# Linear attention and routed experts on one core: the attention step in a new order, with 64-row matmuls in two runs

## Chip, cores, metric

The kernel runs on one core of one Trainium2 chip. The metric is the device time of one execution in microseconds (us); the median of several runs counts. Engines are named as in the profile: PE (TensorE, matmuls), PEld (its weight loads), DVE (VectorE), ACT (ScalarE), POOL (GpSimd), SP (SyncE, which issues DMAs).

## The reference

Four sequences of 1024 tokens of width 128, all float32. Each token goes through a modulated layer norm, causal linear attention with 16 heads of 64 features, a second modulated layer norm, and 8 experts of which each token takes 2.

```python
mod = (_silu(L0_c) @ L0_wmod).reshape(L0_c.shape[0], 6, 1, -1)
sa, ca, ga, sb, cb, gb = (mod[:, 0], mod[:, 1], mod[:, 2], mod[:, 3], mod[:, 4], mod[:, 5])
...
h = _layernorm(x, axis=-1) * (1 + ca) + sa
x = x + ga * _L0_attn_ref(h, L0_attn_omega, L0_attn_wq, L0_attn_wk, L0_attn_wv, L0_attn_wo, L0_attn_bo)
h = _layernorm(x, axis=-1) * (1 + cb) + sb
x = x + gb * _L0_ffn_ref(h, L0_ffn_wg, L0_ffn_w1, L0_ffn_b1, L0_ffn_w2, L0_ffn_b2)
...
proj = jnp.einsum('bhnd,md->bhnm', x, omega)
norm = 0.5 * jnp.sum(x * x, axis=-1, keepdims=True)
return jnp.exp(proj - norm) / math.sqrt(M)
...
phi_q = _phi(q, omega)
phi_k = _phi(k, omega)
kv = jnp.einsum('bhnm,bhnd->bhnmd', phi_k, v)
kv_cumsum = jnp.cumsum(kv, axis=2)
k_cumsum = jnp.cumsum(phi_k, axis=2)
out = jnp.einsum('bhnm,bhnmd->bhnd', phi_q, kv_cumsum)
z = 1.0 / (jnp.einsum('bhnm,bhnm->bhn', phi_q, k_cumsum) + 1e-06)
...
scores = jax.nn.softmax(logits, axis=-1)
gvals, gidx = jax.lax.top_k(scores, K)
...
h = jax.nn.gelu(jnp.einsum('ecd,edh->ech', disp, w1) + b1[:, None, :], approximate=False)
y = jnp.einsum('ech,ehd->ecd', h, w2) + b2[:, None, :]
```

## The kernel before

There are two stages, each a block of five instruction streams (one an engine) with semaphores between them. The order of the work on each engine is the order in which its function `step` is written; nothing reorders it.

**Attention** takes the 4096 tokens in 32 chunks of 128 (NCH, 8 a sequence), one step each, as a pipeline over chunks. In step c TensorE projects chunk c+1, and does the attention of chunk c and the output of chunk c−1. Line numbers are those of the profile:

- `project` (L281 to L283): q, k, their random features pq and pk, and v, each of 1024 columns in two halves (q0, q1, ...). A half is three matmuls of 128x512 (high by high, high by low, low by high part) in one PSUM bank. h in two parts, h_hi and h_lo, comes from ScalarE (`shift_scale`, L640 and L643) and GpSimd (`low`). For k, pk and v the second half takes its 128 tokens shifted by 64, so h is kept with 64 of its 128 columns repeated (128x192); for that xn is transposed on TensorE twice (L601 whole, L602 its first 64 rows).
- Features: VectorE sums squares per head (`sum_squares`, L754) from ScalarE's squares (L621), subtracts (`exponent`, L762), ScalarE takes exp (`exps`, L632). `features_T` (L297) transposes phi_q and phi_k, in halves tq0, tk0, tq1, tk1, which ScalarE copies out (L708).
- The causal attention has half chunks of 64 keys, and all its matmuls are 64x64 tiles, four at a time in the array: `score` (L317) of keys by queries, `attend_state` (L339) on the running state, `attend` (L355) on the masked scores, `state_gain` (L373), what the chunk adds to the state. Each exists for g = 0 and g = 1, eight heads (four pairs) each. VectorE masks the scores (`mask`, L854, four operations of 128x256), adds to the state (`state_add`, L888 and L892) and normalises (`normalise`, L864 to L872).
- `attended_T` (L385) transposes the result, ScalarE copies it (L732), `add_heads` (L510) multiplies by wo.
- Routing of earlier chunks: `routing_T` (L494), `routing_logits` (L498), `routing_rank` (L503, L504) on TensorE, choice and slots on VectorE, gate weights and scatter on GpSimd.

TensorE's step before is: q; routing_T; attend_state(1) of chunk c−1; tq0, tk0; attend(1) of c−1; logits; k; tq1, tk1; attended_T; rank; pq; score(0); add_heads; state_gain(0); pk; the transposes of xn; score(1), attend_state(0), state_gain(1), attend(0); v. `TURNS` names for each PSUM bank who uses it in turn, and `project` waits until the user before has been copied out.

`apart` (L79) is an increment of a semaphore that nobody reads, put between two waits of an engine, or between a wait and an operation.

**Experts.** 16 groups of 512 rows: TensorE transposes the rows (L1333 and L1337), multiplies by w1 (L1348 to L1350), ScalarE applies gelu (L1376), TensorE multiplies by w2 (`down`, L1321), and rows are scattered to y_rows. Before the first group come WARM = 30 transposes of the identity (L1352). At the end each token's two rows are read back in 8 passes: their sum (VectorE L1484, or TensorE L1359 in passes 3, 5, 7, `BY_PE`), the gate (VectorE L1486), and the addition to x (VectorE L1490, or GpSimd L1307 in passes 1, 3, 5, `BY_POOL`).

## Time and profile before

| | |
|---|---|
| median of 3 runs | 787.6 us (786.71 to 789.45) |
| the profiled execution | 787.39 us |
| its span, first to last instruction | 785.7 us, mean granted clock 0.981 |
| PE busy | 729.9 us (93%) |
| DVE busy | 549.1 us (70%) |
| ACT busy | 391.4 us (50%) |
| POOL busy | 338.5 us (43%) |
| attention steps | about 31 to 613 us |
| experts | about 635 to 753 us, then the passes over the result |

All rows here come from the profiled execution, whose time is its own; the median is beside it for the comparison of runs. A start in a row is in us from the start of the span. A PE row's duration is that of the record, with its way through the array; what a matmul costs is the distance from one start to the next.

### The profile page before, as it was taken

To read this page: it belongs to the slowest core of one execution; us is meant where nothing else is said; L and a number is where in the kernel's file an instruction comes from. 1 tells how busy PE (TensorE), PEld (TensorE's weight loads), DVE (VectorE), ACT (ScalarE), POOL (GpSimd) and SP (SyncE) were. 2 spreads that over 40 slices of the span, in tenths; PEclk is the share of its full clock that TensorE was granted. 3 is DMA by queue.
4 is the path that set the end of the run, shared out by engine and by line. 5 is a ranking of instruction groups with operands and counts; after the bars stand their busy time and mean duration, and the time that the engine had idled before them with its cause. 6 is when DMAs were issued, how large, how long until landed. Compare 5 with 4: busy or idle time off the path is not lost. (4 is left out here: it accounts for less than half of the span.)

```text
span 785.7 us, 28433 instructions
## 1 busy us (share of the span) xinstructions
PE 729.9 (93%) x11429; PEld 608.1 (77%) x11429; DVE 549.1 (70%) x1745; ACT 391.4 (50%) x740; POOL 338.5 (43%) x633
## 2 busy tenths in 40 slices
PE   7999999999999999999999999999998779999933
PEld 6777888788888788887878887887876669999921
DVE  6677777777777777777777777777765536565527
ACT  4655555555555555555555555555553124444310
POOL 3003444444444444444444444444444513555552
PEclk9999999999999999999999999999999999999976
DMA  9872000000000000000000000000000044454128
GB/s 257 339 272 110 10 9 10 10 13 12 10 10 10 9 11 10 9 9 10 10 10 9 14 13 10 9 10 9 10 9 10 15 131 143 149 171 137 51 96 265
DMA packets 32713, 47.33 MB, mean 60 GB/s; under 512 B 4132, under 2 KB 20168, under 8 KB 32584
## 3 DMA queue, kind: packets, MB, share of 16 engines
q1 hardware_dynamic: 23296, 32.62, 12.5%
q0 software_dynamic: 4096, 8.42, 3.3%
q10 hardware_dynamic: 5192, 4.47, 1.8%
q8 instruction: 93, 1.52, 0.8%
q14 instruction: 36, 0.29, 0.1%
HBM read 22.21 MB, written 23.36 MB: 58 GB/s over the span
## 5 line engine op out<-in xcount | busy, mean ns | idle before, releaser
L1076 POOL TENSOR_TENSOR both<-prob 128x1 f32<-128x1 f32 x32 | 6.0, 188 | 196.8 <-ACT prob L737 196.8
L1298 POOL DMA_INDIRECT y_rows<-y_sb,row_id x64 | 62.7, 980 | 63.9 <-DVE y_sb L1445 47.8
L1094 POOL DMA_INDIRECT dispatched<-h_cur,slot x64 | 67.5, 1055 | 20.7 <-issue 19.8
L1376 ACT ACTIVATE hidden<-bank,b_col 128x512 f32<-128x512 f32 x64 | 44.0, 688 | 57.5 <-PE bank L1350 54.8
L640 ACT ACTIVATE h_full<-bank,sa_col,ca_col 128x192 f32<-128x192 f32 x32 | 16.4, 512 | 101.5 <-PE bank L602 99.5
L510 PE MATMUL bank<-woT,attT 128*128 128x128 f32 x512 | 65.5, 281 | 0.3 <-ACT attT L732 0.3
L754 DVE TENSOR_REDUCE norm_q<-square_q 128x16 f32<-128x1024 f32 x32 | 39.0, 1220 | 36.9 <-ACT square_q L621 36.9
L510 PEld LDWEIGHTS bank<-woT,attT 128*128 128x128 f32 x512 | 59.6, 191 | 2.4 <-issue 0.4
L1321 PE MATMUL bank<-w_sb,hidden 128*128 128x128 f32 x512 | 59.7, 275 | 0.9 <-issue 0.9
L1321 PEld LDWEIGHTS bank<-w_sb,hidden 128*128 128x128 f32 x512 | 58.4, 192 | 1.3 <-issue 1.3
L708 ACT ACTIVATE phiT_k<-bank 128x512 f32<-128x512 f32 x64 | 38.2, 597 | 42.4 <-PE bank L297 42.4
L762 DVE SCALAR_TENSOR_TENSOR expo_q<-norm_q,bank 128x512 f32<-128x512 f32 x64 | 43.8, 687 | 19.2 <-PE bank L283 18.9
L854 DVE TENSOR_TENSOR scores<-bank,within 128x256 f32<-128x256 f32 x128 | 53.5, 418 | 1.7 <-PE bank L317 1.7
L145 POOL TENSOR_TENSOR rs<-var,power 128x1 f32<-128x1 f32 x64 | 35.5, 555 | 39.4 <-DVE var L140 39.4
L373 PE MATMUL bank<-v_sb,phi_k 64*64 64x65 f32 x1920 | 44.3, 223 | 6.7 <-issue 4.5
L872 DVE TENSOR_TENSOR att<-bank,rden 128x256 f32<-128x256 f32 x128 | 48.3, 419 | 2.2
L632 ACT ACTIVATE phi_q<-expo_q 128x1024 f32<-128x1024 f32 x32 | 33.8, 1057 | 31.6 <-DVE expo_q L762 31.6
L632 ACT ACTIVATE phi_k<-expo_k 128x1024 f32<-128x1024 f32 x32 | 33.9, 1059 | 29.7 <-issue 22.1
L317 PEld LDWEIGHTS bank<-phiT_q,phiT_k 64*64 64x64 f32 x2048 | 35.7, 134 | 14.7 <-issue 12.7
L373 PEld LDWEIGHTS bank<-v_sb,phi_k 64*64 64x64 f32 x1920 | 36.5, 134 | 13.6 <-issue 9.9
L651 ACT COPY v_sb<-bank 128x512 f32<-128x512 f32 x64 | 37.5, 587 | 18.6 <-PE bank L283 15.0
L355 PE MATMUL bank<-v_sb,scores 64*64 64x65 f32 x2048 | 45.0, 223 | 1.4 <-issue 1.4
(238 smaller groups left out, 2093.1 us busy)
## 6 DMA issues: line engine op xcount, KB each, us to landing
dispatched<-blank SPq DMA_DIRECT2D x16, 524.0 KB, 3.0
region<-dispatched SPq DMA_DIRECT2D x30, 262.0 KB, 3.0
y_rows<-blank SPq DMA_DIRECT2D x8, 512.0 KB, 4.4
w_nat<-in_L_ffn_w_dram SPq DMA_DIRECT2D x8, 256.0 KB, 3.5
y_got<-y_rows SPq DMA_DIRECT2D x8, 256.0 KB, 6.9
y_got<-y_rows ACTq DMA_DIRECT2D x8, 256.0 KB, 7.8
out_dram<-x_sb SPq DMA_DIRECT2D x8, 256.0 KB, 2.3
w_sb<-in_L_ffn_w_dram ACTq DMA_DIRECT2D x6, 256.0 KB, 3.3
```

The lines of the kernel that those rows point to most:

```text
L355: mm = pe.matmul(out(i, z, side), scores[keys, (2 * g + z) * 4 + i, :], v_sb[par][keys, 8 * z + 4 * g + i, :], start=(j == 0 and side == 0 ...
L373: mm = pe.matmul(psum[bank][half_rows(z), i * VW:(i + 1) * VW], phi["k"][par][toks, h * M:(h + 1) * M], v_sb[par][toks, 8 * z + 4 * g + i, :],
L510: mm = pe.matmul(psum[7][:, 0:D], attT[:, t, :], woT[:, t, :], start=(t == 0), stop=(t == NP - 1))
L632: act.activation(phi[k][nxt][:], expo[k][:], ACT.Exp).then_inc(sem(f"phi_{k}_ready"), 1)
L754: dve.tensor_reduce(norm[k][:], square[k][:].rearrange("p (h d) -> p h d", d=DH), AX, ALU.add).then_inc(sem(f"norm_{k}_ready"), 1)
L762: dve.scalar_tensor_tensor(out=expo[k][:].rearrange("p (t z m) -> p z t m", z=2, m=M)[:, half], in0=norm[k][:, half * 8:half * 8 + 8].unsq ...
L854: dve.tensor_tensor(scores[:, g * 4:g * 4 + 4, :], psum[BANK[f"a{g}"]][:, 0:4 * HALF].rearrange("p (h t) -> p h t", t=HALF), within[:], AL ...
L872: dve.tensor_tensor(heads[:, z], o[:, :, 0:DH], rden[g][:, z, :].unsqueeze(2).to_broadcast([P, 4, DH]), ALU.mult)\
L1094: pool.indirect_dma_start(out=dispatched[:, :], in_=h2_cur[par][:], in_offset=None, out_offset=bass.IndirectOffsetOnAxis(ap=slot[par][:, k ...
L1298: pool.indirect_dma_start(out=y_rows[:, :], out_offset=bass.IndirectOffsetOnAxis(ap=row_id[par][:, t:t + 1].bitcast(U32), axis=0), in_=y_s ...
L1321: mm = pe.matmul(psum[bank][:, t * D:(t + 1) * D], hidden[par][:, k, t * P:(t + 1) * P], w2_sb[w][:, k, :], start=(k == 0), stop=(k == KH ...
L1376: act.activation(hidden[par][:, k, :], psum[2 + k][:], ACT.Gelu, bias=b1_col[:, bass.ds(e * KH + k, 1)]).then_inc(sem(f"hid{k}_out"), 1)
```

## The change

The attention step of TensorE is written in another order. q; tq0, tk0; k; tq1, tk1; then a first run of 64-row matmuls: attend_state(1) of chunk c−1, score(0), attend(1) of chunk c−1, score(1), state_gain(0); then v; routing_T; pq; logits; the transpose of xn, once; attended_T; a second run: attend_state(0), state_gain(1), attend(0); then pk0, rank, pk1, add_heads. So the half g = 1 of a chunk is attended a step later in both kernels, but now with its state's part and the scores of the next chunk in one run. The other engines' steps follow that order. The banks are shared in another way; the scores of both halves lie in one bank for each z, and phiT_q is kept twice. The masks are two operations of 128x512 instead of four of 128x256. h_full and h_hi are 128x256, read from a bank's 128 columns twice. All `apart` are gone. The opening projects v before the last weights and pq and pk after. Among the experts WARM is 40, 12 more transposes stand between the two pairs of the first rows (BETWEEN), 158 behind the last `down` (CLOSING), and VectorE adds all passes to x (`BY_POOL` is gone).

```diff
-        def apart(eng):
-            eng.sem_inc(sem("wait_passed"), 1)
...
-                TURNS = {0: ["q0", "k0", "pq0", "pk0", "v0"], 1: ["q1", "k1", "pq1", "pk1", "v1"],
-                         2: ["tk0", "tk1", "a0", "a2"], 3: ["tq0", "tq1", "a1", "late0", "a3", "late1"],
-                         4: ["attT0", "o0", "o2"], 5: ["attT1", "o1", "o3"],
-                         6: ["early0", "early1"], 7: ["h2T", "lg", "rank", "wo", "hT"]}
+                TURNS = {0: ["q0", "k0", "v0", "pq0", "pk0"], 1: ["q1", "k1", "v1", "pq1", "pk1"],
+                         2: ["tk0", "tk1", "a0", "attT0"], 3: ["tq0", "tq1", "a1", "attT1"],
+                         4: ["o0", "o2", "h2T", "lg"], 5: ["o1", "o3"],
+                         6: ["late0", "hT", "late1", "rank"], 7: ["early0", "early1", "wo"]}
...
                             if kind[:-1] == "q":
-                                pe.wait_ge(sem(f"v{kind[-1]}_out"), times(c + 1))
+                                pe.wait_ge(sem(f"pk{kind[-1]}_out"), times(c + 1))
...
-                            pe.wait_ge(sem(f"gain{1 - g}_out"), c + g)
-                            if j < CPB - 1:
-                                pe.wait_ge(sem(f"a{2 * g + 1}_out"), c + 1)
-                            apart(pe)
+                            if g == 0:
+                                pe.wait_ge(sem("v0_out"), c + 1)
+                                pe.wait_ge(sem("v1_out"), c + 1)
...
+                            else:
+                                pe.wait_ge(sem("gain0_out"), c + 1)
+                                if live(c, 2):
+                                    pe.wait_ge(sem("hT_out"), c + 3)
...
+                            features_T("tq1", c, par)
+                            features_T("tk1", c, par)
+                            if tail:
+                                attend_state(1, c - 1, nxt, (j - 1) % CPB)
+                            score(0, c, par)
+                            if tail:
+                                attend(1, c - 1, nxt, (j - 1) % CPB)
+                            score(1, c, par)
+                            state_gain(0, c, par, j)
+                            if front:
+                                project("v0", c, nxt)
+                                project("v1", c, nxt)
...
-                            act.activation(h_full[:], psum[7][:, 0:P + HALF], ACT.Identity, bias=sa_col[:, own], scale=ca_col[:, own])
...
+                            rows = psum[7 if c < 0 else BANK["hT"]][:, 0:P].unsqueeze(1).to_broadcast([P, 2, P])
+                            act.activation(h_full[:], rows, ACT.Identity, bias=sa_col[:, own], scale=ca_col[:, own])
...
+                            def mask(z):
+                                dve.wait_ge(sem(f"a{z}_in"), c + 1)
+                                dve.tensor_tensor(scores[:].rearrange("p (g y i) t -> p y g (i t)", g=2, y=2)[:, z],
+                                                  psum[BANK[f"a{z}"]][:].rearrange("p (g x) -> p g x", g=2),
+                                                  within[:].rearrange("p i t -> p (i t)").unsqueeze(1).to_broadcast([P, 2, 4 * HALF]),
+                                                  ALU.mult).then_inc(sem(f"a{z}_out"), 1)
...
-                WARM = 30
+                WARM = 40
+                BETWEEN = 12
+                CLOSING = 158
-                BY_POOL = (1, 3, 5)
...
+                                for i in range(BETWEEN):
+                                    pe.transpose(psum[5][:, 0:P], ident[:], ident[:])
...
+                        for i in range(CLOSING):
+                            pe.transpose(psum[5][:, 0:P], ident[:], ident[:])
...
-                            if i not in BY_POOL:
-                                dve.tensor_tensor(x_pass(i), x_pass(i), y0, ALU.add).then_inc(sem("out_ready"), 1)
+                            dve.tensor_tensor(x_pass(i), x_pass(i), y0, ALU.add).then_inc(sem("out_ready"), 1)
```

First place: TensorE, in a step in the middle of the attention stage. Before, from the last pq matmul to the first pk matmul:

```order
L283 MATMUL bank<-wpq_hi,h_lo 128x512
L317 MATMUL bank<-phiT_q,phiT_k 64x64 x16
L510 MATMUL bank<-woT,attT 128x128 x8
L373 MATMUL bank<-v_sb,phi_k 64x65 x16
L281 MATMUL bank<-wpk_hi,h_hi 128x512
```

Score(0) and state_gain(0) stood each alone between 128-row work. After, from the end of attend_state(1) to the first v matmul (L308 is score, L346 attend, L373 state_gain, L277 project):

```order
L330 MATMUL bank<-mid,phiT_q 64x65 x2
L308 MATMUL bank<-phiT_q,phiT_k 64x64 x16
L346 MATMUL bank<-v_sb,scores 64x65 x16
L308 MATMUL bank<-phiT_q,phiT_k 64x64 x16
L373 MATMUL bank<-v_sb,phi_k 64x65 x16
L277 MATMUL bank<-wv_hi,h_hi 128x512
```

They stand now side by side, with attend_state(1) ahead of them, and v behind instead of pk. Second place: ScalarE in the first half of a step, before (L621 squares, L708 copies of the transposed features, L716 and L721 routing):

```order
L621 ACTIVATE square_q<-bank 128x512 x2
L716 COPY h2T<-bank 128x128
L708 ACTIVATE phiT_k<-bank 128x512
L721 COPY lg_now<-bank 128x8
L708 ACTIVATE phiT_q<-bank 128x512
L621 ACTIVATE square_k<-bank 128x512 x2
L708 ACTIVATE phiT_k<-bank 128x512
L708 ACTIVATE phiT_q<-bank 128x512
```

And after (L612 squares, L696 copies, L639 the copies of v, L701 and L703 routing):

```order
L612 ACTIVATE square_q<-bank 128x512 x2
L696 ACTIVATE phiT_q<-bank 128x512
L696 ACTIVATE phiT_k<-bank 128x512
L612 ACTIVATE square_k<-bank 128x512 x2
L696 ACTIVATE phiT_q<-bank 128x512
L696 ACTIVATE phiT_k<-bank 128x512
L639 COPY v_sb<-bank 128x8x64 x2
L701 COPY h2T<-bank 128x128
L703 COPY lg_now<-bank 128x8
```

The copy of tk1, the last of the four, follows two squares and the copy of tq1 as before, but score(0) now comes sooner behind the transposes; v's copies moved up from the end of the step.

## Rows read from the trace of the kernel before

**Rows 1.** Busy time by engine, 90 to 190 us, a window: length, busy (instructions), clock, DMA.

```profile
90.00:190.00 100.00, 98.86 (x1803) 81.14 (x1805) 76.62 (x252) 55.22 (x109) 46.02 (x96) 1.00 0.03 9
```

**Rows 2.** Timeline of PE, first q matmul of steps 1 and 30: start, duration.

```profile
46.62 0.47 PE L281 MATMUL bank<-wq_hi,h_hi 128*128 128x512 f32 x1
...
578.63 0.47 PE L281 MATMUL bank<-wq_hi,h_hi 128*128 128x512 f32 x1
```

**Rows 3.** Timeline of PE within one step.

```profile
302.07 0.40 PE L283 MATMUL bank<-wv_hi,h_lo 128*128 128x512 f32 x1
302.54 0.47 PE L281 MATMUL bank<-wq_hi,h_hi 128*128 128x512 f32 x1
...
311.22 0.40 PE L283 MATMUL bank<-wpq_hi,h_lo 128*128 128x512 f32 x1
311.54 0.69 PE L317 MATMUL bank<-phiT_q,phiT_k 64*64 64x64 f32 x32
...
314.15 0.68 PE L373 MATMUL bank<-v_sb,phi_k 64*64 64x65 f32 x16
314.76 0.50 PE L281 MATMUL bank<-wpk_hi,h_hi 128*128 128x512 f32 x1
315.10 0.40 PE L282 MATMUL bank<-wpk_lo,h_hi 128*128 128x512 f32 x1
...
316.46 0.27 PE L602 MATMUL bank<-ident,xn 64*128 64x64 f32 x1
316.66 0.69 PE L317 MATMUL bank<-phiT_q,phiT_k 64*64 64x64 f32 x32
...
317.64 0.63 PE L373 MATMUL bank<-v_sb,phi_k 64*64 64x65 f32 x16
318.15 0.70 PE L355 MATMUL bank<-v_sb,scores 64*64 64x65 f32 x32
```

**Rows 4.** Timeline of PE one step later, the end of attend_state and state_gain.

```profile
335.19 0.63 PE L339 MATMUL bank<-mid,phiT_q 64*64 64x65 f32 x16
335.98 0.70 PE L373 MATMUL bank<-v_sb,phi_k 64*64 64x65 f32 x32 [0.16 <-issue]
```

**Rows 5.** Timeline of ACT in the same step: two squares, one pass of h.

```profile
307.76 1.22 ACT L621 ACTIVATE square_k<-bank 128x512 f32<-128x512 f32 x2 [0.18 <-PE bank L283]
...
316.87 0.51 ACT L640 ACTIVATE h_full<-bank,sa_col,ca_col 128x192 f32<-128x192 f32 x1 [3.34 <-PE bank L602]
```

**Rows 6.** Groups of DVE by line, 90 to 590 us: count, busy, mean ns, idle.

```profile
L854 DVE TENSOR_TENSOR scores<-bank,within 128x256 f32<-128x256 f32 x109 | 45.6, 418 | 0.0
```

**Rows 7.** Timeline of PE in the opening.

```profile
19.82 0.50 PE L281 MATMUL bank<-wpq_hi,h_hi 128*128 128x512 f32 x1 [0.25 <-ACT square_k L621]
```

**Rows 8.** Timeline of DVE in the opening.

```profile
20.93 0.68 DVE L771 TENSOR_TENSOR wv_lo<-bank,wv_hi 128x512 fp32r<-128x512 f32 x1
```

**Rows 9.** Timeline of PE from the end of attention to the first rows.

```profile
628.34 5.44 PE L489 MATMUL bank<-ident 128*128 128x128 f32 x48
...
635.55 3.46 PE L1352 MATMUL bank<-ident 128*128 128x128 f32 x30 [1.77 <-PEq L264]
...
639.97 0.44 PE L1337 MATMUL bank<-ident,rows 128*128 128x128 f32 x2 [0.47 <-DVE rows L1398]
```

**Rows 10.** Timeline of PE at the end: last down projection, pair sums.

```profile
751.81 1.95 PE L1321 MATMUL bank<-w_sb,hidden 128*128 128x128 f32 x16
770.31 7.09 PE L1359 MATMUL bank<-y_got,ident 128*128 128x512 f32 x12 [16.55 <-DMA y_got<-y_rows]
```

**Rows 11.** Timeline of DVE at the end.

```profile
774.00 0.69 DVE L1486 TENSOR_TENSOR y_got<-bank,gb_b 128x512 f32<-128x512 f32 x1 [1.90 <-PE bank L1359]
...
775.45 1.64 DVE L1486 TENSOR_TENSOR y_got<-y_got,gb_b 128x512 f32<-128x512 f32 x1
...
782.18 0.69 DVE L1490 TENSOR_TENSOR x_sb<-x_sb,y_got 128x512 f32<-128x512 f32 x1
```

**Rows 12.** Busy time by engine in 2 us at the end, a window; clock after the engines.

```profile
770.00:772.00 2.00, 1.69 (x2) 0.83 (x3) 1.97 (x2) 0.00 (x0) 0.82 (x1) 0.50 1.05 369
```

More of the change, by code:

```diff
@@ L325, in attend_state @@
                         def attend_state(g, c, par, j):
-                            for z in range(2):
-                                if g == 0:
-                                    pe.wait_ge(sem(f"attT{z}_out"), c)
-                                else:
+                            if g == 0:
+                                if c >= 2:
+                                    pe.wait_ge(sem("lg_out"), c - 1)
+                            else:
+                                for z in range(2):
                                     pe.wait_ge(sem(f"o{z}_out"), c + 1)
                             pe.wait_ge(sem(f"gain{g}_out"), c + 1)
-                            apart(pe)
                             for i in range(4):
@@ L549, in step @@
                                 project("q1", c, nxt)
[L550 to L562 removed]
+                            if c == 0:
+                                pe.wait_ge(sem("mod_used"), 4)
+                            features_T("tq0", c, par)
+                            features_T("tk0", c, par)
                             if front:
@@ L565, in step @@
                                 project("k1", c, nxt)
-                            if back:
-                                features_T("tq1", c, par)
-                                features_T("tk1", c, par)
+                            features_T("tq1", c, par)
[10 more added lines that the diff above has]
+                                project("v1", c, nxt)
+                            if last:
+                                routing_T(c, par)
+                            if front:
+                                project("pq0", c, nxt)
+                                project("pq1", c, nxt)
+                            if last:
+                                routing_logits(c)
+                            if live(c, 2):
+                                pe.wait_ge(sem("gain0_out"), c + 1)
+                                pe.wait_ge(sem("xn_ready"), c + 3)
+                                pe.transpose(psum[BANK["hT"]][:, 0:P], xn[par][:], ident[:]).then_inc(sem("hT_in"), 1)
                             if tail:
@@ L571, in step @@
                                 attended_T(1, c)
+                            if c == 0:
+                                pe.wait_ge(sem("woT_ready"), 2)
+                            attend_state(0, c, par, j)
+                            state_gain(1, c, par, j)
+                            attend(0, c, par, j)
+                            if front:
+                                project("pk0", c, nxt)
                             if last:
@@ new lines, in step @@
+                            if live(c, 3):
+                                first_moments(dve, c + 3)
+                            if front:
+                                sum_squares("k", c)
+                            if tail:
+                                normalise(1, c - 1)
+                            if back:
+                                state_add(0)
+                                mask(0)
+                                mask(1)
+                            if front:
+                                exponent("q", 0, c)
+                                exponent("q", 1, c)
@@ new lines, in step @@
+                            if live(c, 3):
+                                first_norm(dve, c + 3, nxt)
+                            if last and c != NCH:
+                                choose()
+                            if back:
+                                state_add(1)
+                            if front:
+                                exponent("k", 0, c)
+                            if last and c != NCH:
+                                find_places()
+                            if front:
+                                exponent("k", 1, c)
@@ new lines, in step @@
+                            if back:
+                                normalise(0, c)
+                            if tail:
+                                dve.wait_ge(sem("x2_ready"), times(c - 1))
+                                dve.wait_ge(sem("wo_in"), c)
+                                dve.tensor_tensor(upd[0][:], psum[BANK["wo"]][:, 0:D], bo_b[:], ALU.add).then_inc(sem("wo_out"), 1)
+                            if last and c != NCH:
+                                find_slots()
+                            if c == NCH:
+                                last_norm(c)
+                            elif c == NCH + 1:
@@ L996, in step @@
                                 moments(dve, "ln2", x2_now[:], st2, mv2, var2, c)
-                            if front:
-                                exponent("k", 0, c)
-                            if back:
-                                mask(3)
-                            if front:
-                                exponent("k", 1, c)
-                            if last and not (isinstance(c, int) and c == NCH):
-                                find_slots()
-                            if back:
-                                mask(2)
-                                state_add(1)
-                                normalise(0, c)
-                            if live(c, 3):
-                                first_norm(dve, c + 3, nxt)
                         opening()
```

304 lines of the change are left out of this document (104 added, 200 removed).

## The prediction, made before the changed kernel ran

> **What bounds the kernel now.** I read the windows first: between 90 and 190 us TensorE is busy 98.86 us of 100 at a granted clock of 1.00, VectorE 76.62, ScalarE 55.22 and GpSimd 46.02 [rows 1]. So in the attention stage, three quarters of the span, TensorE's own order of work is the time, and a microsecond goes only where TensorE's step gets shorter. Next, its timeline for the period of a step: the first q matmul starts at 46.62 for step 1 and at 578.63 for step 30 [rows 2], 29 steps of 18.345 us. Then one step in the same view, row by row [rows 3], for where TensorE pays without doing work. Three places show:
>
> - **A change between 128-row and 64-row matmuls.** Within a run of 64-row groups, one group follows the next by 0.51 us (317.64 to 318.15). A group between 128-row work takes 0.61 (314.15 to 314.76); the f32r matmul ahead of one keeps its place 0.32 instead of 0.23 (311.22 to 311.54), and the first behind takes 0.34 (314.76 to 315.10). The extras are 0.10, 0.09 and 0.11: a run of its own costs some 0.30 to 0.34, and 0.40 where the group ahead of a switch is at its longest. I take 0.34.
> - **The q projection behind v.** From the last v matmul to the first q matmul 0.47 passes where 0.23 would do [rows 3]: q's bank still waits for ScalarE's copy of v. That is 0.24 a step.
> - **state_gain(1) behind the masks.** It follows attend_state by 0.79 at 335.19 [rows 4], against 0.51 in a run: 0.3, in most steps.
>
> **The change, part by part.**
>
> *Runs.* Before, a step has five 64-row runs (attend_state, attend, score, state_gain, and the group of four at its end); after, two. Three fewer at 0.34 give −1.02. The 64-row transpose of xn also goes: 0.20 (316.46 to 316.66) [rows 3]. Nothing is cheaper inside a run: the groups and their matmuls are all still there.
>
> The Trainium skill, "TensorEngine Tiling (Array Packing)", Key Properties, says that a change of tiling mode drains TensorE. The trace agrees, with about 0.34 a run; no number here is from that page.
>
> *The two old waits.* q0 now follows eight output matmuls and waits for the exponents of pk, not for v; pk0 is far enough ahead: −0.24. state_gain(1) no longer shares a bank with a mask: −0.30.
>
> *New waits.* score(0) comes directly behind tq1, tk1 and attend_state, and needs ScalarE's copy of tk1. From the moment TensorE begins k1 it has 3 × 0.23 + 8 × 0.11 + 0.10 + 0.51 = 2.2 us of work. ScalarE begins its squares some 0.26 after that moment (a matmul's row lasts 0.40 where the next begins after 0.23, and 0.1 for the semaphore) and has two squares, 1.22 for the pair [rows 5], then two copies of the same 128x512, 1.1 to 1.2: 2.6. So +0.40 (0.3 to 0.6); behind score(0) in TensorE's order stand attend, score(1), state_gain(0) and all the rest, so it is paid in full. pq0 waits for the copy of v0, with only v1 and one transpose between: +0.13 of the old 0.24 stays.
>
> *ScalarE's two passes of h* become 128x256 instead of 128x192 (0.51); an operation on 128x512 takes 0.61 [rows 5]. On the line through these two it would be 0.53 each, in proportion to the columns 0.68; I take 0.57, nearer to the line, since the size is nearer to 192. They lie between the transposition of xn and state_gain(1), beside eight transposes and attend_state on TensorE (1.5 us with the switch). Two passes and the way there and back take 1.3 us: hidden, with 0.2 to 0.3 to spare. At 0.68 each there are still 0 to 0.1 left; a higher price is in the rivals.
>
> *VectorE* loses four masks at 0.418 [rows 6] for two of 128x512; the nearest operation of that size from a bank takes 0.69 [rows 11]. −0.3 a step of some 14 (76.62 in 100 us), not on the path. attT now shares its banks with the masks; between run 1 and attT TensorE has v, routing, pq and hT (12 matmuls at 0.23 and three small ones, 3.2 to 3.4 us), and VectorE has state_add and the masks left then, some 2.2: hidden by about 1.0. The semaphore instructions that go from every engine's queue (apart) lie between operations; on TensorE their gain is contained in the waits above, and I give them nothing else.
>
> The step: 18.29 (the usual one; some are longer) − 1.02 − 0.20 − 0.24 − 0.30 + 0.40 + 0.13 = 17.06, so −1.23, over 31 steps **−38.1 us**.
>
> *Opening.* v is projected where pq stood at 19.82 [rows 7], but the second half of its low part is only done at 20.93 + 0.68 = 21.61 [rows 8]. Start 21.7 against 19.82 is 1.9 later, of which pq's later place gives some 0.7 back: **+1.2** (0.9 to 1.9).
>
> *End of attention.* Other waits for the routing of the last chunks and other fillers; I find terms from −1.3 (a stretch at half clock that goes) to +2.5 and take **0**.
>
> *Experts' start.* Ten more warming transposes and twelve more between the two pairs of rows. 30 took from 635.55 to about 638.8, and the second pair began at 639.97, some 0.93 later than TensorE was free for it [rows 9]. 22 × 0.109 − 0.93 = **+1.5**; nothing covers that, since the first hidden matmul waits for that pair.
>
> *Tail.* GpSimd's three additions go to VectorE, 3 × 0.66 = +2.0. Three multiplications (one shown) that took 1.64 beside GpSimd's additions, against 0.69 [rows 11], should take 0.69: −2.9. The 158 transposes behind the last down projection (from 753.8 [rows 10]) end at 771.0, 0.7 behind the time of the first pair sum, but that sum then runs at full clock: its rows at 0.50 [rows 12] took to 773.9, now 1.8 us from 771.0, so 772.8. VectorE's wait of 1.90 [rows 11] becomes about 1.0: −0.9. Sum **−1.7** (−3 to 0).
>
> Sum: −38.1 + 1.2 + 0 + 1.5 − 1.7 = −37.1. Against the profiled execution's 787.39 (0.2 below the median of the runs) that gives **750.3 us**. With a run's price at 0.28 or 0.40 it is 756 or 745.
>
> **Rivals.**
> 1. *score(0) does not wait* (ScalarE goes through its queue faster than I sum): −12.4, 738. Against it: the copies stand behind the squares in ScalarE's order. 0.10.
> 2. *Half the price of a run belongs to its groups*, and remains: 3 × 0.17 × 31 = 15.8, so 766 (0.11); if all of it remains, 782 (0.04). For it: matmuls in a run also wait on each other; against: 0.51 against 0.61, and the 0.09 and 0.11 on either side.
> 3. *The passes of h cost 0.9*, because the second half of their output reads the same columns again: 2 × 0.33 − 0.25 = 0.4 a step, 763. 0.08. The Trainium skill, "ScalarE: Activation LUTs", What ACT_TABLE_LOAD costs, has 186 ns + 0.833 a column and 93 for each pointer operand: an estimate of 0.585, by which the sum stays as it is; for 192 columns it gives 0.53, and the trace 0.51.
> 4. *Transposes do not hold the clock at the end.* Then they run at half speed, as the pair sum did [rows 12]: about 30 at 0.11 and 128 at 0.22 end near 785, three pair sums at half speed (3.6 each) end at 796, and VectorE at 797 instead of 782.9 [rows 11]. The tail would be +14.4 instead of −1.7: 766. Against it: 48 transposes took 5.44 us just before the experts, 0.11 each, which is full clock [rows 9]. 0.05. It is the rule in the Trainium skill, "TensorE: Matmul & The Clock Gate", Part 4, that a transpose does not count as busy work for the clock; those 48 rows speak against it here.
> 5. *Slower: a ring through three engines closes.* With the new order VectorE's masks release exponents of q and k (with state_add and choose between, 5.4 us), ScalarE's exp of k, squares and copies follow (5.7), then score(0) and run 1 (2.0), then the normalisation and masks again (2.2): 15.3, and with ten hand-overs at 0.1 some 16.3 a step. It decides as soon as it exceeds TensorE's 17.06, and is slower than before above 18.29, that is from 2.0 us of longer operations on. Masks over a whole bank at 1.64 each, as VectorE's multiplication beside GpSimd [rows 11], would be +1.9, and a little more in the normalisation gives a step of 18.5: 787.4 + 6.5 + 1.0 = 795. Against it: the durations of before already contain GpSimd at 46%. 0.06.
>
> **How the numbers follow.** The forecast, 745 to 756, has 0.56; the rivals have 0.10, 0.11 and 0.04, 0.08, 0.05, 0.06 as given. The range of 742 to 767 takes in all but 738, 782 and 795, together 0.20. The measurement can tell about 0.3%, 2.4 us, from no change; only a ring of about 18.3 a step lies within that, a third of rival 5: 0.02. The rest of it is slower, 0.04; everything else is faster, 0.94.
>
> **What would show it.** Each step of TensorE's timeline 17.0 to 17.1 apart; two runs of 64-row groups; a gap of 0.3 to 0.6 ahead of score(0), released by ScalarE's copy of tk1; no gap at state_gain(1) and under 0.2 at pq0; the passes of h near 0.57; the first step 1.2 later, the first hidden matmul of the experts 1.5 later against the end of attention, no multiplication of 1.64 at the end, and clock 1.00 through the last transposes. The prediction is wrong if the runs' saving shows as longer groups, if an engine other than TensorE is what TensorE waits for by more than 0.8 a step, or if the clock falls at the end.

## The result and the profile after

The changed kernel takes 749.54 us (median of 10 runs, 747.51 to 751.29) against 788.12 for the kernel before in the same rounds; the ratio is 0.9503, 95% interval 0.9477 to 0.9528. The forecast was 750.3 in 742 to 767. The profiled execution took 749.34 us, with a span of 747.6 at a mean granted clock of 0.997.

The page after, engines and clock in 40 slices:

```profile
PE 710.5 (95%) x11581; PEld 611.9 (82%) x11581; DVE 547.1 (73%) x1684; ACT 384.1 (51%) x740; POOL 336.4 (45%) x630
...
PEclk9999999999999999999999999999999999999999
```

A window of the attention stage (length, then PE, PEld, DVE, ACT, POOL, clock), which answers to [rows 1]:

```profile
90.00:190.00 100.00, 98.67 (x1910) 84.31 (x1911) 82.07 (x264) 59.30 (x119) 49.66 (x101) 1.00 0.03 10
```

TensorE is as full as before, so it still bounds this stage; the others are busier because about the same busy time a step lies in less time (VectorE 14.04 us a step, before 14.06). The first q matmuls of steps 1 and 30 in the timeline of PE, as in [rows 2]:

```profile
46.62 0.47 PE L277 MATMUL bank<-wq_hi,h_hi 128*128 128x512 f32 x1 [0.27 <-DVE expo_k L754]
...
542.72 0.48 PE L277 MATMUL bank<-wq_hi,h_hi 128*128 128x512 f32 x1
```

29 steps in 496.10 us, 17.107 each against 18.345. One step of it in the same view, to be laid beside [rows 3]:

```profile
301.51 0.48 PE L277 MATMUL bank<-wq_hi,h_hi 128*128 128x512 f32 x1
...
305.68 0.60 PE L294 MATMUL bank<-ident,phi_k 128*128 128x128 f32 x4
306.21 0.28 PE L330 MATMUL bank<-state,phiT_q 64*64 64x65 f32 x2
...
307.07 0.69 PE L308 MATMUL bank<-phiT_q,phiT_k 64*64 64x64 f32 x32 [0.17 <-ACT phiT_k L696]
307.59 0.65 PE L346 MATMUL bank<-v_sb,scores 64*64 64x65 f32 x32
308.06 0.65 PE L308 MATMUL bank<-phiT_q,phiT_k 64*64 64x64 f32 x32
308.52 0.73 PE L373 MATMUL bank<-v_sb,phi_k 64*64 64x65 f32 x32
309.19 0.50 PE L277 MATMUL bank<-wv_hi,h_hi 128*128 128x512 f32 x1
...
310.68 0.27 PE L495 MATMUL bank<-ident,h_cur 128*128 128x128 f32 x1
310.82 0.50 PE L277 MATMUL bank<-wpq_hi,h_hi 128*128 128x512 f32 x1
...
316.80 1.95 PE L515 MATMUL bank<-woT,attT 128*128 128x128 f32 x16
318.50 0.47 PE L277 MATMUL bank<-wq_hi,h_hi 128*128 128x512 f32 x1
```

The step is 318.50 − 301.51 = 16.99. score(0) follows the begin of attend_state by 0.86, where 0.47 is a group's time inside this run (307.59 to 308.06): a wait of 0.39, released by ScalarE's phiT_k. Against the 0.52 that the same two groups are apart where nothing is waited for (v0_ahead, below) it is 0.34. add_heads takes 1.70 to the next q; before, between two 64-row runs, 1.98 (312.17 to 314.15).

Where the 38.1 us of the span went, each stretch from rows of the two traces:

| stretch | before | after | difference | forecast |
|---|---|---|---|---|
| start to q of step 1 (opening and step 0) | 46.62 | 46.62 | 0.0 | 0.0 (+1.2 − 1.2) |
| 29 steps, 1 to 29 | 532.01 | 496.10 | −35.9 | −35.7 |
| step 30 and end of attention, to the first warming transpose | 56.92 | 54.35 | −2.6 | −1.2 |
| first warming transpose to first hidden matmul | 6.26 | 8.69 | +2.4 | +1.5 |
| expert groups, to the end of the last down | 111.95 | 111.79 | −0.2 | 0 |
| tail | 31.94 | 30.05 | −1.9 | −1.7 |

The experts' start after, timeline of PE, which answers to [rows 9]:

```profile
597.07 4.56 PE L1318 MATMUL bank<-ident 128*128 128x128 f32 x40 [1.79 <-PEq L260]
602.39 0.44 PE L1297 MATMUL bank<-ident,rows 128*128 128x128 f32 x2 [0.76 <-DVE rows L1365]
602.66 1.47 PE L1299 MATMUL bank<-ident 128*128 128x128 f32 x12
603.97 0.38 PE L1303 MATMUL bank<-ident,rows 128*128 128x128 f32 x2
605.76 0.51 PE L1314 MATMUL bank<-rowsT_hi,wq_hi 128*128 128x512 f32 x1 [1.40 <-DVE rowsT_lo L1419]
```

The first rows came 4.6 us behind the first warming transpose (VectorE's merge began at 601.71), before 2.8 (638.38). The tail after, timeline of PE and then of DVE, beside [rows 10] and [rows 11]:

```profile
717.38 17.41 PE L1322 MATMUL bank<-ident 128*128 128x128 f32 x158
734.63 1.88 PE L1327 MATMUL bank<-y_got,ident 128*128 128x512 f32 x4
```

```profile
736.62 0.69 DVE L1450 TENSOR_TENSOR y_got<-bank,gb_b 128x512 f32<-128x512 f32 x1 [1.00 <-PE bank L1327]
...
744.11 0.69 DVE L1453 TENSOR_TENSOR x_sb<-x_sb,y_got 128x512 f32<-128x512 f32 x1
```

### The profile page after: what moved, and what is told of

It is laid out like the page before. It is cut to its first block and busy times, and to the rows that moved or that the text cites. A ratio compares the mean times of both kernels' runs of the same rounds, so it can differ in the third digit from the quotient of the medians.

```text
span 747.6 us, 27606 instructions
## 1 busy us (share of the span) xinstructions
PE 710.5 (95%) x11581; PEld 611.9 (82%) x11581; DVE 547.1 (73%) x1684; ACT 384.1 (51%) x740; POOL 336.4 (45%) x630
## 5 line engine op out<-in xcount | busy, mean ns | idle before, releaser
L639 ACT COPY v_sb<-bank 128x512 f32<-128x512 f32 x64 | 37.6, 588 | 107.2 <-PE bank L279 103.8
L1009 POOL TENSOR_TENSOR h_lo<-h_full,h_hi 128x192 fp32r<-128x192 f32 x32 | 19.1, 597 | 138.9 <-ACT h_hi L632 138.9
L515 PEld LDWEIGHTS bank<-woT,attT 128*128 128x128 f32 x512 | 61.9, 191 | 3.1 <-ACT attT L725 0.6
L515 PE MATMUL bank<-woT,attT 128*128 128x128 f32 x512 | 62.4, 275 | 0.4 <-ACT attT L725 0.4
L754 DVE SCALAR_TENSOR_TENSOR expo_k<-norm_k,bank 128x512 f32<-128x512 f32 x64 | 44.0, 688 | 19.6 <-PE bank L279 19.6
L308 PE MATMUL bank<-phiT_q,phiT_k 64*64 64x64 f32 x2048 | 43.1, 221 | 6.0 <-ACT phiT_k L696 5.9
L746 DVE TENSOR_REDUCE norm_k<-square_k 128x16 f32<-128x1024 f32 x32 | 39.0, 1219 | 12.4 <-ACT square_k L612 12.3
L612 ACT ACTIVATE square_q<-bank 128x512 f32<-128x512 f32 x64 | 38.1, 599 | 19.3 <-PE bank L279 18.2
L373 PE MATMUL bank<-v_sb,phi_k 64*64 64x65 f32 x1920 | 44.3, 219 | 3.0 <-issue 2.4
L308 PEld LDWEIGHTS bank<-phiT_q,phiT_k 64*64 64x64 f32 x2048 | 36.1, 134 | 10.5 <-ACT phiT_k L696 10.5
L346 PE MATMUL bank<-v_sb,scores 64*64 64x65 f32 x2048 | 43.1, 218 | 1.6 <-issue 1.6
L330 PE MATMUL bank<-mid,phiT_q 64*64 64x65 f32 x1024 | 43.7, 224 | 0.0
L373 PEld LDWEIGHTS bank<-v_sb,phi_k 64*64 64x64 f32 x1920 | 38.4, 134 | 3.6 <-issue 3.5
```

What stands on the lines that cost most here:

```text
L308: mm = pe.matmul(psum[BANK[f"a{z}"]][keys, col:col + HALF], phiT["k"][0][r, 4 * g + i, keys], phiT["q"][par][r, 4 * g + i, half_rows(side) ...
L330: mm = pe.matmul(out(i, z, side), phiT["q"][par][r, 4 * g + i, half_rows(side)], (mid if side else state[par])[r, 4 * g + i, :], start=(i ...
L346: mm = pe.matmul(out(i, z, side), scores[keys, (2 * g + z) * 4 + i, :], v_sb[par][keys, 8 * z + 4 * g + i, :], start=(j == 0 and side == 0 ...
L373: mm = pe.matmul(psum[bank][half_rows(z), i * VW:(i + 1) * VW], phi["k"][par][toks, h * M:(h + 1) * M], v_sb[par][toks, 8 * z + 4 * g + i, :],
L515: mm = pe.matmul(psum[BANK["wo"]][:, 0:D], attT[:, t, :], woT[:, t, :], start=(t == 0), stop=(t == NP - 1))
L746: dve.tensor_reduce(norm[k][:], square[k][:].rearrange("p (h d) -> p h d", d=DH), AX, ALU.add).then_inc(sem(f"norm_{k}_ready"), 1)
```

## Experiments

What to see in each is the step's length: it is the distance between q matmuls in PE's timeline, and its median over steps 1 to 29 differs by 0.02 or less between kernels whose attention is the same. The medians of the runs carry besides what the opening and the end of attention do in each run.

| kernel | median, us | ratio to before, 95% | step, median us |
|---|---|---|---|
| before | 788.12 | 1 | 18.30 |
| after | 749.54 | 0.9503 (0.9477 to 0.9528) | 16.96 |
| v0_ahead | 743.64 | 0.9424 (0.9375 to 0.9472) | 16.68 |
| filler_inside | 756.76 | 0.9601 (0.9547 to 0.9655) | 17.29 |
| filler_outside | 751.10 | 0.9510 (0.9453 to 0.9567) | 17.01 |
| rows64_back | 757.40 | 0.9609 (0.9560 to 0.9657) | 17.31 |
| no_apart | 785.57 | 0.9962 (0.9945 to 0.9980) | 18.34 |
| four_masks | 749.74 | 0.9513 (0.9485 to 0.9541) | 16.95 |
| short_start | 751.19 | 0.9527 (0.9500 to 0.9553) | 16.96 |
| no_closing | 750.85 | 0.9528 (0.9502 to 0.9554) | 16.96 |
| before_pair | 794.80 | 1.0108 (1.0057 to 1.0159) | 18.50 |
| split_run | 755.57 | 0.9606 (0.9560 to 0.9652) | 17.23 |
| v0_hT | 739.36 | 0.9391 (0.9348 to 0.9433) | 16.57 |
| attend_first | 746.17 | 0.9475 (0.9441 to 0.9509) | 16.83 |

**The price of a run, first in the changed kernel.** A transpose inside the first run, and one outside it:

```diff
 in state_gain(0), behind its waits:
+                                pe.transpose(psum[BANK["early0"]][:, 0:P], ident[:], ident[:])
```

> The changed kernel with one more transpose of the identity (128 rows) in each step, between score(1) and state_gain(0), inside the first 64-row run; its bank is cleared by state_gain(0). Theory (an extra pair of changes between 128-row and 64-row work costs about 0.34 beside the transpose's own 0.11): 0.45 a step, x 32 = 14.4 us more, about 764. Rival (the price belongs to the groups and not to the change): 0.11 to 0.15 a step, 3.5 to 5 us more, about 754.

```diff
 in project("v0"), behind its waits:
+                                pe.transpose(o[:, 0:P], ident[:], ident[:])
```

> The changed kernel with one more transpose of the identity in each step, at the beginning of the v0 projection, behind the first 64-row run, into a bank that v0 clears. Control for the transpose inside the run. Theory: it pays its own 0.11 a step and no change of mode, x 31 = 3.4 us more, about 753. Rival (any further 128-row instruction costs what the one inside the run costs): 10 us or more.

Inside +0.33 a step, outside +0.05: the two extra changes of mode cost 0.28. The time rose by 7 us, where the theory had 14 and the rival 3.5 to 5; the step's +0.33 lies between the theory's 0.45 and the rival's 0.11 to 0.15. The next one cuts the run with v0's matmuls instead:

```diff
                                 attend(1, c - 1, nxt, (j - 1) % CPB)
+                            if front:
+                                project("v0", c, nxt)
                             score(1, c, par)
                             state_gain(0, c, par, j)
                             if front:
-                                project("v0", c, nxt)
                                 project("v1", c, nxt)
```

> The changed kernel with v0 projected between attend(1) and score(1), so that the first run is cut in two by 128x512 matmuls, three runs a step. score(0) still waits for ScalarE as before. Theory (0.34 a run with such neighbours): the step rises from 16.96 to 17.2 or 17.3, x 31 = 8 to 10 us more, 757 to 760; pq0's wait for the copy of v0 goes, which is worth up to 0.05. Rival (masks come late too, since score(1) moves back by 0.69): a gap ahead of attended_T, and more than 0.4 a step.

Timeline of PE in split_run, from attend(1) to routing_T:

```profile
313.30 0.65 PE L346 MATMUL bank<-v_sb,scores 64*64 64x65 f32 x32
313.87 0.50 PE L277 MATMUL bank<-wv_hi,h_hi 128*128 128x512 f32 x1
...
314.77 0.69 PE L308 MATMUL bank<-phiT_q,phiT_k 64*64 64x64 f32 x32
315.28 0.65 PE L373 MATMUL bank<-v_sb,phi_k 64*64 64x65 f32 x32
315.86 0.50 PE L277 MATMUL bank<-wv_hi,h_hi 128*128 128x512 f32 x1
...
316.67 0.27 PE L495 MATMUL bank<-ident,h_cur 128*128 128x128 f32 x1
```

3.37 us, where the changed kernel takes 3.09 (307.59 to 310.68) for the same work: 0.28, and the step +0.27. Two kinds of neighbour give the same price.

**The same in the kernel before: one run fewer.**

```diff
-                            if tail:
-                                attend_state(1, c - 1, nxt, (j - 1) % CPB)
...
                                 features_T("tk0", c, par)
                             if tail:
+                                attend_state(1, c - 1, nxt, (j - 1) % CPB)
+                            if tail:
                                 attend(1, c - 1, nxt, (j - 1) % CPB)
```

> The kernel before with one edit: attend_state(1) moved behind tq0 and tk0, so that it stands directly ahead of attend(1) and a step has four 64-row runs instead of five. Nothing else is moved. Theory (a run costs about 0.34, whatever else the change does; with transposes as neighbours 0.28, as the transpose inside the run gave): step 18.29 - 0.28 to 0.34, x 31 = 9 to 10.5 us less, 777 to 779. Rival (the gain of the change came from its waits and banks, and a run costs little): 3 us or less.

Slower by 0.20 a step: neither theory nor rival. Timeline of PE in before_pair:

```profile
309.77 0.27 PE L339 MATMUL bank<-state,phiT_q 64*64 64x65 f32 x2
...
310.76 0.70 PE L355 MATMUL bank<-v_sb,scores 64*64 64x65 f32 x32 [0.29 <-PE bank L339]
```

attend starts 0.99 behind the begin of attend_state, and TensorE's own matmul releases it: attend waits on the semaphore of attend_state's last matmul (o_begun), and without another group between the two it begins that much later. 0.99 − 0.51 = 0.48 lost, less about 0.28 for the run, is the 0.20. In the changed kernel score(0) and state_gain(1) stand in exactly these places. A test of that, with the changed kernel:

```diff
                             if tail:
                                 attend_state(1, c - 1, nxt, (j - 1) % CPB)
-                            score(0, c, par)
                             if tail:
                                 attend(1, c - 1, nxt, (j - 1) % CPB)
+                            score(0, c, par)
                             score(1, c, par)
```

> The changed kernel with attend(1) ahead of score(0) instead of behind it, in the first run. In the kernel before with attend_state(1) directly ahead of attend(1), attend began 0.99 behind the begin of attend_state instead of 0.5. Theory (attend waits until attend_state's last matmul is through, which takes some 0.5 where no other group stands between): that wait takes the place of score(0)'s wait of 0.39, since ScalarE's copy is then there; the step is 16.96 to 17.1, 749 to 754. Rival (attend had waited for something of the kernel before, such as VectorE): score(0)'s wait is covered by attend instead, the step falls by 0.39 to 16.6, about 738.

Timeline of PE in attend_first:

```profile
305.99 0.27 PE L330 MATMUL bank<-state,phiT_q 64*64 64x65 f32 x2
...
306.77 0.70 PE L346 MATMUL bank<-v_sb,scores 64*64 64x65 f32 x32
307.29 0.30 PE L308 MATMUL bank<-phiT_q,phiT_k 64*64 64x64 f32 x8
```

attend now follows by 0.78, a wait of 0.27, and score(0) no longer waits. So the wait comes with the neighbourhood of the two groups and not with VectorE, but it is shorter here than the 0.48, and being shorter than ScalarE's 0.39 it makes the step 0.13 shorter, between the two forecasts. Why it is shorter is open: the kernel before has two more waits and an `apart` ahead of attend, and no run takes these away alone.

**The wait of score(0).**

```diff
                             if front:
+                                project("v0", c, nxt)
+                            if tail:
                                 attend_state(1, c - 1, nxt, (j - 1) % CPB)
...
-                                project("v0", c, nxt)
                                 project("v1", c, nxt)
...
+                                if half == 0 and c >= 1:
+                                    act.wait_ge(sem("o2_in"), c)
+                                    act.wait_ge(sem("o3_in"), c)
```

> The changed kernel with v0 projected ahead of the first 64-row run (v1 stays behind it); ScalarE's copy of v0 waits until attend(1) has read the buffer. Theory (score(0) waits 0.39 us a step for ScalarE's copy of tk1, and nothing else stands behind that wait): the 0.69 of v0 covers it, the step falls from 17.0 to 16.6, 0.39 x 30 = 12 us less, about 738. Rival (the wait only moves: the masks or the copy of v0 are late for attT or pq0 instead): the step stays within 0.1 of 17.0, 747 to 750, and a gap stands ahead of pq0 or attended_T.

Timeline of PE in v0_ahead:

```profile
304.39 0.40 PE L279 MATMUL bank<-wv_hi,h_lo 128*128 128x512 f32 x1
305.23 0.65 PE L308 MATMUL bank<-phiT_q,phiT_k 64*64 64x64 f32 x32
...
306.64 0.24 PE L373 MATMUL bank<-v_sb,phi_k 64*64 64x65 f32 x1
...
307.41 0.50 PE L277 MATMUL bank<-wv_hi,h_hi 128*128 128x512 f32 x1
...
308.21 0.27 PE L495 MATMUL bank<-ident,h_cur 128*128 128x128 f32 x1
308.23 0.48 PE L277 MATMUL bank<-wpq_hi,h_hi 128*128 128x512 f32 x1
...
309.04 0.50 PE L277 MATMUL bank<-wpq_hi,h_hi 128*128 128x512 f32 x1
```

score(0) is 0.84 behind the last v0 matmul with attend_state between them (rows left out): no wait is left, so 0.34 to 0.39 a step are gained there. pq0's wait goes too (308.21 to 308.23, 0.14 in the changed kernel), but pq1 now follows pq0 by 0.81 instead of 0.69, since its bank waits for the copy of v1: these two cancel. The step fell by 0.28 only, because the last group of the run is slower: from its begin to the v1 matmul behind it 0.77 pass here (306.64 to 307.41), in the changed kernel 0.65, in split_run, where it is the second of two groups, 0.58 (medians over the steps). So a run of five groups without a wait loses 0.12 to 0.19 at its end; why is open. The theory's wait is shown, its 12 us are not reached. The next kernel moves the transpose of xn into pq1's gap:

```diff
                             if front:
                                 project("pq0", c, nxt)
+                            if live(c, 2):
+                                pe.wait_ge(sem("gain0_out"), c + 1)
+                                pe.wait_ge(sem("xn_ready"), c + 3)
+                                pe.transpose(psum[BANK["hT"]][:, 0:P], xn[par][:], ident[:]).then_inc(sem("hT_in"), 1)
+                            if front:
                                 project("pq1", c, nxt)
```

> The changed kernel with v0 ahead of the first run (as in v0_ahead) and the transpose of xn moved between pq0 and pq1. In v0_ahead pq1 began 0.81 behind pq0 instead of 0.69, because ScalarE's copy of v1 was late. Theory (the transpose fills that wait): step 16.68 to 16.57, x 30 = 3 us less than v0_ahead, about 740. Rival (the transpose then waits itself for state_add(0), whose bank it shares): a gap ahead of it, no gain, 743 to 746.

The step fell by 0.11 to 16.57, as the theory had it, and the time to 739.36, the shortest of all here: its ratio of 0.9391 and the changed kernel's 0.9503 have intervals that lie apart (those of v0_hT and v0_ahead overlap).

**Single parts.** The 64-row transpose of xn put back, with h of 128x192:

```diff
-                                pe.transpose(psum[BANK["hT"]][:, 0:P], xn[par][:], ident[:]).then_inc(sem("hT_in"), 1)
+                                pe.transpose(psum[BANK["hT"]][:, 0:P], xn[par][:], ident[:])
+                                pe.transpose(psum[BANK["hT"]][:, P:P + HALF], xn[par][0:HALF, :], ident[0:HALF, 0:HALF]).then_inc(sem("hT_in"), 1)
```

> The changed kernel with the 64-row transpose of xn put back, and h again 128x192 instead of 128x256. Theory (that transpose costs 0.20 a step on TensorE, and the passes of h are hidden in either form): 0.20 x 30 = 6 us more, about 755.5. Rival A (ScalarE's longer passes of h had cost part of that): 3 us or less more. Rival B (it is a pair of changes of mode like a run): 0.34 to 0.45 a step, 10 to 13 us more.

+0.35 a step, rival B: here it stands between two 128-row transposes and pays a change on either side. Before it stood ahead of a 64-row run.

```diff
         def apart(eng):
-            eng.sem_inc(sem("wait_passed"), 1)
+            return
```

> The kernel before without the semaphore increments between waits (apart), nothing else changed. Theory (TensorE's own order bounds the step; the increments cost VectorE and GpSimd only idle time, and of TensorE's two old waits, 0.24 and 0.30 a step, some tenth of a microsecond each at most): the same within 5 us, 783 to 788. Rival (a good part of what the whole change gave comes from shorter hand-overs): 10 us or more faster, 778 or less.

By the runs 0.4% or 3 us are gained, inside the theory's range, and not the rival's 10; where they lie is not settled. The step in its profile is 18.34, no shorter. That execution was the slowest of its runs (791.44), and a part of that is the clock, which fell as the experts began; a window there (PEclk behind the engines):

```profile
641.00:649.00 8.00, 6.13 (x18) 4.59 (x18) 2.88 (x13) 2.83 (x5) 0.00 (x0) 0.57 0.52 169
```

The expert groups take 113.93 us in it instead of 111.95.

```diff
-                                dve.tensor_tensor(scores[:].rearrange("p (g y i) t -> p y g (i t)", g=2, y=2)[:, z],
...
...
+                                for g in range(2):
+                                    ins = dve.tensor_tensor(scores[:, (2 * g + z) * 4:(2 * g + z) * 4 + 4, :],
...
```

> The changed kernel with the masks as four operations of 128x256 again, over the same two banks. Theory (VectorE gets 0.3 a step more, and attT has some 1.0 to spare behind the masks): no difference, within 1.5 us of the changed kernel. Rival (the masks stand in a ring that bounds the step): 0.3 x 31 = 9 us more.

No difference in step or time. The masks in two operations are worth nothing here, and no ring through VectorE bounds the step.

```diff
-                WARM = 40
-                BETWEEN = 12
+                WARM = 30
+                BETWEEN = 0
```

> The changed kernel with WARM 30 and BETWEEN 0 again. Theory (the first rows' load ends after the 40 warming transposes, so ten of them cost nothing there; the twelve between hold up the second pair by about 1.0): 0.5 to 1.5 us less, if the clock stays at 1.00 through the first group; first hidden matmul about 7.5 us after the first warming transpose instead of 8.7. Rival (without them the clock falls in the wait and the first group runs in part at half speed): 1 to 3 us more.

Timeline of PE in short_start, then a window:

```profile
598.02 3.47 PE L1318 MATMUL bank<-ident 128*128 128x128 f32 x30 [1.78 <-PEq L260]
602.79 0.44 PE L1297 MATMUL bank<-ident,rows 128*128 128x128 f32 x2 [1.30 <-DVE rows L1365]
...
605.16 0.80 PE L1314 MATMUL bank<-rowsT_hi,wq_hi 128*128 128x512 f32 x1 [1.40 <-DVE rowsT_lo L1419]
605.75 0.63 PE L1315 MATMUL bank<-rowsT_hi,wq_lo 128*128 128x512 f32 x1
606.18 0.63 PE L1316 MATMUL bank<-rowsT_lo,wq_hi 128*128 128x512 f32 x1
```

```profile
604.00:608.00 4.00, 2.84 (x7) 2.26 (x8) 2.15 (x8) 1.07 (x2) 0.00 (x0) 0.59 0.72 213
```

The rival's mechanism shows: the first hidden matmul comes 7.14 behind the first warming transpose instead of 8.69, but TensorE had idled 1.30 and 1.40 with few transposes between, the clock fell (0.59 in that window), and the matmuls take 0.43 each instead of 0.23. The rival's 1 to 3 us more are not shown: the expert groups take 113.13 us instead of 111.79, so the 1.55 gained and the 1.34 lost nearly cancel, and the median, 1.65 higher, has a ratio whose interval overlaps. Of the four traces here with 30 transposes and none between (before, before_pair, no_apart, short_start) the clock fell at this place in two, of the ten with 40 and 12 in none.

```diff
-                CLOSING = 158
+                CLOSING = 0
```

> The changed kernel without the 158 transposes behind the last down projection. Theory (they hold the clock for the first pair sum, which without them runs at half speed as in the kernel before): the clock falls to 0.5 after the down projection, the first pair sum begins some 0.7 us earlier and takes 3.6 instead of 1.9 us, VectorE's wait for it grows by 1.0: 1 us more. Rival (transposes do not hold the clock, or the later passes absorb the wait): no difference, within 0.5 us.

Timeline of PE and of DVE in no_closing, then windows:

```profile
734.18 8.11 PE L1327 MATMUL bank<-y_got,ident 128*128 128x512 f32 x12 [16.98 <-DMA y_got<-y_rows]
```

```profile
738.07 0.69 DVE L1450 TENSOR_TENSOR y_got<-bank,gb_b 128x512 f32<-128x512 f32 x1 [2.98 <-PE bank L1327]
```

```profile
720.00:726.00 6.00, 0.00 (x0) 0.00 (x0) 0.00 (x0) 0.00 (x0) 2.91 (x3) 0.71 0.15 45
726.00:732.00 6.00, 0.00 (x0) 0.00 (x0) 3.06 (x5) 0.00 (x0) 0.00 (x0) 0.50 0.95 319
```

The clock falls while TensorE is idle, and VectorE waits 2.98 for the first sum instead of 1.00. From the end of the last down (717.21) to the end of the span (749.0) 31.8 us pass, 1.8 more than with the transposes, where it is 30.0 to 30.2 in all ten traces that have them; the median is 1.3 higher, with intervals that overlap.

No run puts back alone the two old waits (q0 behind v, state_gain(1)), the order of the opening or GpSimd's additions; their terms are read from the traces.

## Why the prediction came out as it did

The total, the step and the tail agree with the measurement within the bounds that were given, but the sum is closer than its terms, because misses cancel, and that is luck. The usual step fell by 1.34 and not by 1.23, which is 3 us over 29 steps; long steps, most of them with a stall (at the end of this document), took 2.8 us of it back. The end of attention came out 1.4 below the forecast, the experts' start 0.9 above it.

- **Runs** (−1.02, 0.34 each). The step lost 1.34 (18.30 to 16.96). The other terms measured: q0 no longer behind v −0.22, state_gain(1) −0.29 (attend_state to state_gain was 0.80 in 28 of the 32 steps, 0.47 in the others), xn −0.26, score(0) +0.34 to +0.39, pq0 +0.12. That leaves −1.03 to −1.08 for three runs, 0.34 to 0.36 each, as a remainder. A run added to the changed kernel costs 0.28, the low end of what was given. Both hold: the price is paid in the neighbours too, and the old neighbours were dear. Adding up PE's distances from start to start, as a mean over the usual steps (27 before, 26 after; those longer by 0.4 are left out):

```
us a step                        before   after
add_heads                          1.98    1.70
logits                             0.24    0.13
transposes of xn                   0.40    0.14
tq, tk                             1.90    1.76
v                                  1.73    1.51
all 64-row groups                  4.91    4.53   (with score(0)'s new wait)
pk                                 1.49    1.58
attended_T                         0.87    0.97
q, k, pq, rank, routing_T          4.75    4.64
```

  Of the 0.38 that the groups lost, state_gain(1)'s old wait is 0.29, against score(0)'s new one; so the groups themselves gave back 0.43 to 0.48 for the three runs, and the rest is their neighbours'. add_heads alone, which lay between two runs and now lies between pk1 and q, gave back 0.28. So rival 2 is wrong: a group does not keep a run's price. The Trainium skill's rule ("TensorEngine Tiling (Array Packing)", Key Properties) that a change of mode drains TensorE agrees with all of these, 0.28 for an added run here.
- **xn** (−0.20) was sized by one of its two distances only: both together went from 0.40 to 0.14.
- **score(0)** (+0.40) measured 0.34 to 0.39 and **pq0** (+0.13) 0.12 (310.68 to 310.82 where 0.02 to 0.03 passes in split_run, whose pq1 waits instead); rival 1 is wrong.
- **The passes of h** (0.57) measured 0.56, and state_gain(1) follows attend_state by 0.52: hidden. Rival 3 is wrong. By forms, ScalarE after:

```profile
L631 ACT ACTIVATE h_full<-bank,sa_col,ca_col 128x256 f32<-128x256 f32 x26 | 14.7, 563 | 0.0
```

  The estimate from the Trainium skill's page "ScalarE: Activation LUTs", What ACT_TABLE_LOAD costs, was 0.585.
- **VectorE's masks** cost nothing in either form (four_masks), and rival 5's ring did not close; attended_T waits nowhere in a usual step.
- **Opening** (+1.2) and step 0 (−1.2) come to 0.0 by step 1, as the table has it, but both were mis-sized and cancel by luck: the first q was only 0.36 later, and step 0 only 0.36 shorter (14.83 for 15.19). In the ten other traces of kernels made from the changed one it lay between 31.9 and 34.4, against 31.43 before.
- **End of attention** (0) was −1.4 here, and not by the stretch at half clock that might have gone, which is still there, in a window after (before, 613 to 617, the clock was 0.57):

```profile
582.00:587.00 5.00, 3.85 (x23) 3.85 (x24) 2.99 (x19) 0.30 (x2) 3.09 (x8) 0.66 0.00 0
```

  Between these kernels the table's stretch varies from 52.1 to 56.9, with stalls (below) and with how often the clock falls in it (never in filler_inside, rows64_back and split_run, twice in v0_ahead and no_apart); the forecast could not do better than a range.
- **Experts' start** (+1.5) missed: +2.4. The step of it that failed is that the rows come at a fixed time behind the block's start. They came 1.8 later in this execution; in filler_outside, where they came as early as before, the first hidden matmul lay 7.71 behind the first warming transpose, +1.45. What the prediction left out altogether is what those transposes are for: short_start shows that with late rows the first group then runs in part at half clock.
- **Tail** (−1.7; the terms as written add up to −1.8) came out at −1.9, with the terms as given: VectorE's wait 1.90 became 1.00, no multiplication takes 1.64 any more, and the three additions came on top. Rival 4 is wrong: 158 transposes ran at 0.11 each and the clock stayed at 1.00 to their end. The rule in the Trainium skill, "TensorE: Matmul & The Clock Gate", Part 4, that transposes do not count as busy work for the clock, differs from that measurement on these f32 transposes, and the measurement decides.

## What to carry to other kernels

Where one engine is full, count the changes of tile shape in its order and read their price in the neighbours too: here 0.28 to 0.36 us for each run, most of the gain of 38 us. A group that waits on the matmuls just ahead of it needs another group between (0.27 to 0.48 otherwise), and a new order should be searched for the copy that is now late: 0.69 us of independent work ahead of score(0) and one transpose between pq0 and pq1 took another 10 us off. A longer run has a price of its own: without a wait in it, its last group took 0.77 us instead of 0.58 to 0.65.

## What the runs showed of the hardware, unexpected

- TensorE now and then stands still, mostly within or right behind a 64-row group, and the profile names no releaser: two matmuls then begin 0.75 to 1.55 us apart, not at all in before_pair, five times in v0_ahead and in v0_hT. Timeline of PE after, inside state_gain(0):

```profile
327.51 0.33 PE L373 MATMUL bank<-v_sb,phi_k 64*64 64x65 f32 x2 [1.31 <-issue]
```

  Before there was one within the steps (at 576.51). In the changed kernel three long steps (17.65, 18.58 and 18.93) make the difference between the mean of 17.107 and the median of 16.96; the stall above lies in the second of them. The traces point at where they come from. The page counts a DMA queue of its own for instructions, here after (packets, MB, share of 16 engines):

```profile
q8 instruction: 92, 1.51, 0.9%
```

  Between step 1 and the end of step 30 the fourteen traces have 38 places where two matmuls begin over 0.75 us apart. In all 38 the later one begins 2.2 to 2.85 us after a 16 KB packet of this queue has started; only 10% of all moments in that stretch have such a packet at that distance. So TensorE seems to wait there for instructions that are still on their way. This is a coincidence in time, 38 of 38; no run changes the stream of instructions to test it.
- VectorE began to merge the experts' first rows between 2.8 and 5.3 us behind the first warming transpose in these runs, behind the same DMAs.
